# Local attention of a two-layer kernel: value products for four heads at once, output projection on four row tiles

## The edit

A value product now has one half tile's keys and all four heads: the four heads are its moving columns (4 x 96, or 4 x 64), and the four token tiles of a unit lie on the four column tiles. The queries of the second half that belong to the next tile are a product of their own (4 x 32 columns). So the sums have (token tile, channel) on the partitions and (head, token) along the free axis. The output projection follows that layout: its weights are laid out in the prologue once for each head and token tile, and each chunk is projected by 16 products of 32 rows and 128 columns, the four token tiles on the four row tiles and in four PSUM banks, the heads summed one after the other. Waits change with it: a projection of a chunk waits for both chunks of its half, and so does the residual sum; the next norm's first product waits for the second chunk's residual, and its first mean for all four sums.

```diff
-OUT_WEIGHTS = ("a_wo", "g_wo", "l_wo", "r_wo")
+OUT_WEIGHTS = ("a_wo", "g_wo", "r_wo")
...
+        l_wo = sb("l_wo", [P, G, P], F32)
...
+        def by_tile(i, j):
+            return bank(i)[32 * j:32 * j + 32].rearrange("p (h s) -> p h s", h=G)
+        def projected(c):
+            return ps[:, 4 * (c // CB):4 * (c // CB) + 4, c % CB * P:(c % CB + 1) * P]
...
-                dve.wait_ge(s_lin, outputs(u, c))
+                dve.wait_ge(s_lin, outputs(u, c | 1 if u == U_AL else c))
...
-                if bias is None:
+                if u == U_AL:
+                    to = ch(dst, c).rearrange("p (j s) -> p j s", s=P)
+                    ins = nc.vector.tensor_tensor(to, projected(c), to, ALU.add)
+                elif bias is None:
...
+                        if n == 5 and c == 0:
+                            wait_source(pe, n, 1)
                         wait_source(pe, n, c)
...
+                        if n == 5 and c == 1:
+                            pe.wait_ge(s_mid, NC)
                         mm(bank(3 + c), c_("mean"), nsq[:, c - 1]).then_inc(n_var, 1)
...
-                mm(ps[:, 6, 0:2], c_("by_head"), vsb[:, VAT["r_bq"]:VAT["r_bq"] + 2]).then_inc(s_fa, 1)
+                for j in range(4):
+                    for hd in range(G):
+                        ins = mm(ps[32 * j:32 * j + 32, 6, hd * P:(hd + 1) * P], c_("dense")[:, 32 * hd:32 * hd + 32],
+                                 w_("l_wo"))
+                ins.then_inc(s_fa, 1)
+                mm(ps[:, 7, 3 * P:3 * P + 2], c_("by_head"), vsb[:, VAT["r_bq"]:VAT["r_bq"] + 2])
...
+                    st, heads = n % 2, probs_of(n)
+                    opens = g % 2 == 0
                     for j in range(4):
-                        t = 4 * (n % 2) + j
                         for half in range(2):
-                            q0 = t * P + HB * half
-                            q1 = min(q0 + W_L, S)
-                            cut = CH if q0 < CH < q1 else q1
-                            for lo, hi in ((q0, cut), (cut, q1)):
-                                if lo == hi:
-                                    continue
-                                first = g % 2 == 0 and (lo in (0, HB, CH))
-                                for hd in range(G):
-                                    ins = mm(bank(4 + 2 * half + lo // CH)[32 * hd:32 * hd + 32, lo % CH:(hi - 1) % CH + 1],
-                                             vq[HB * half:HB * (half + 1), KT * b + t, g // 2, g % 2],
-                                             probs_of(n)[HB * half:HB * (half + 1), hd,
-                                                            j * W_L + lo - q0:j * W_L + hi - q0], first, False)
+                            rows = slice(HB * half, HB * (half + 1))
+                            lo, w = HB * half, min(W_L, P - HB * half)
+                            mm(by_tile(4 + 2 * half + st, j)[:, :, lo:lo + w],
+                               vq[rows, KT * b + 4 * st + j, g // 2, g % 2], heads[rows, :, j * W_L:j * W_L + w],
+                               opens and (half, st, j) != (1, 1, 0), False)
+                    rows = slice(HB, P)
+                    if opens and st == 0:
+                        mm(by_tile(6, 0)[:, :, 0:WIN_L], qd[rows, T:T + WIN_L], heads[rows, :, 0:WIN_L], False, False)
+                    for j in range(4 - st):
+                        lo = j * W_L + HB
+                        ins = mm(by_tile(7 if j == 3 else 6 + st, (j + 1) % 4)[:, :, 0:WIN_L],
+                                 vq[rows, KT * b + 4 * st + j, g // 2, g % 2], heads[rows, :, lo:lo + WIN_L],
+                                 opens and j == 3, False)
                     ins.then_inc(q["pv"], 1)
...
                 def project(c):
-                    pe.wait_ge(q["o"], was["o"] + divided_up_to(a, c))
-                    mm(bank(c), w_(wo), ch(nums, c)).then_inc(s_lin, 1)
+                    pe.wait_ge(q["o"], was["o"] + divided_up_to(a, c | 1 if a == AL else c))
+                    if a != AL:
+                        mm(bank(c), w_(wo), ch(nums, c)).then_inc(s_lin, 1)
+                        return
+                    for hd in range(G):
+                        for j in range(4):
+                            rows = slice(32 * j, 32 * j + 32)
+                            ins = mm(projected(c)[:, j], l_wo[rows, hd], ch(nums, c)[rows, hd * P:(hd + 1) * P],
+                                     hd == 0, hd == G - 1)
+                    ins.then_inc(s_lin, 1)
```

More of the change, by code:

```diff
@@ L1194, in weight_copies @@
                 dve.wait_ge(s_fa, 5)
-                nc.vector.tensor_copy(rb[:], ps[:, 6, 0:2]).then_inc(s_fb, 1)
+                nc.vector.tensor_copy(l_wo[:], ps[:, 6, :].rearrange("p (h s) -> p h s", h=G)).then_inc(s_fb, 1)
                 dve.wait_ge(s_fa, 6)
+                nc.vector.tensor_copy(rb[:], ps[:, 7, 3 * P:3 * P + 2])
                 for k, name in enumerate(OUT_WEIGHTS):
@@ L1327, in add_odd @@
                     b, g = PASSES[k]
-                    to = half_out[g // 2][:, b * S + HB:(b + 1) * S].rearrange("p (t s) -> p t s", s=HB)
+                    to = half_out[g // 2][:, b * S:(b + 1) * S].rearrange("p (t s) -> p t s", s=HB)[:, :, 0:WIN_L]
                     dve.wait_ge(q["oe"], was["oe"] + k // 2 + 1)
-                    nc.vector.tensor_tensor(to[:, :, 0:W_L - HB],
-                                            two(6)[:, HB:S].rearrange("p (t s) -> p t s", s=HB)[:, :, 0:W_L - HB],
-                                            to[:, :, 0:W_L - HB], ALU.add).then_inc(q["oc"], 1)
+                    nc.vector.tensor_tensor(to, two(6).rearrange("p (t s) -> p t s", s=HB)[:, :, 0:WIN_L], to, ALU.add)\
+                        .then_inc(q["oc"], 1)
                 for n in range(2 * len(PASSES)):
```

## The computation

```python
# 16 query heads of 8 channels, 4 key/value heads, window of 32 tokens
def local_gqa_attn(x, wq, wk, wv, wo):
    q = split_heads(x @ wq, H)
    k = split_heads(x @ wk, KVH)
    v = split_heads(x @ wv, KVH)
    q, k = (rope(q, BASE_L), rope(k, BASE_L))
    q, k = (qk_norm(q), qk_norm(k))
    k, v = (repeat_kv(k), repeat_kv(v))
    i = jnp.arange(x.shape[1])
    diff = i[:, None] - i[None, :]
    mask = (diff >= 0) & (diff < WIN)
    return merge_heads(sdpa(q, k, v, mask)) @ wo
# in the layer: x = x + local_gqa_attn(rmsnorm(x, norm2_w), ...), then a layer norm
```

## Where the time went without the edit

| | before |
|---|---|
| median of 3 runs | 1045.05 us |
| profiled execution, its own time | 1040.65 us |
| its span on the core | 1038.5 us |
| PE busy | 941.5 us (91%), 10552 matmuls |
| PEld busy | 431.6 us (42%), 10552 loads |
| DVE busy | 533.6 us (51%) |
| ACT busy | 540.7 us (52%) |
| chain that ended last | PE 77%, ACT 9%, DVE 5%, issue 3%, DMA 3% |
| instruction queue q8 | 83 packets, 1.36 MB |

### Profiler output for the unedited kernel

How to read it: one execution, slowest core, us unless ns; L and a number is a source line. 1 busy time by engine, 2 the same in 40 slices (tenths; PEclk the granted TensorE clock), 3 DMA queues, 4 the chain that set the end, 5 groups by cost and what they waited for, 6 DMA issues and landing times.

```text
span 1038.5 us, 23939 instructions
## 1 busy us (share of the span) xinstructions
PE 941.5 (91%) x10552; PEld 431.6 (42%) x10552; DVE 533.6 (51%) x870; ACT 540.7 (52%) x767; POOL 146.3 (14%) x164
## 2 busy tenths in 40 slices
PE   7488979899999988868899799998999999999998
PEld 4366743423333335753333344434333333344443
DVE  4356624623333266565456545556666666523554
ACT  6034536589999956443645551236454554555121
POOL 4101020331001003110011040000223233004000
PEclk9789989989999998797999899999999999999999
DMA  7653140010000000000000026400000000001641
GB/s 210 204 144 104 51 169 0 0 43 2 2 2 2 2 1 2 4 4 1 1 0 0 1 62 151 116 1 0 2 2 2 3 2 2 0 1 31 161 127 52
DMA packets 16479, 43.23 MB, mean 42 GB/s; under 512 B 4812, under 2 KB 5260, under 8 KB 14700
## 3 DMA queue, kind: packets, MB, share of 16 engines
q1 hardware_dynamic: 16376, 41.71, 14.6%
HBM read 36.91 MB, written 4.55 MB: 40 GB/s over the span
## 4 chain that ended last, share of the span: by engine, by line
PE 77%; ACT 9%; DVE 5%; issue 3%; DMA 3%; SPq 2%; POOL 0%; DVEq 0%; POOLq 0%
PE ps L1612 76%; ACT nrr L800 1%; ACT nrr L802 1%; DMA stf<-aux 1%; ACT nsq L793 1%; DMA scr_q<-work 1%; ACT work L1072 1%; SPq L578 1%; DVE stf L1580 1%; SPq L572 1%; ACT work L873 0%; ACT nrr L810 0%; DMA stf<-scr_k 0%; ACT nrr L807 0%; DVE mxq L1233 0%
## 5 line engine op out<-in xcount | busy, mean ns | idle before, releaser
L1612 PE MATMUL ps<-rq,stf 32*64 32x512 f32 (+4 forms) x4096 | 206.1, 452 | 14.0 <-issue 11.0
L1612 PE MATMUL ps<-work,vbuf 64*32 64x96 f32 (+6 forms) x3712 | 193.9, 370 | 4.8 <-issue 4.4
L1612 PE MATMUL ps<-hz,wsb 128*128 128x512 f32 (+1 forms) x352 | 157.9, 603 | 5.0 <-ACT nsq L826 2.5
L933 ACT ACTIVATE work<-ps 128x1024 f32<-128x1024 f32 x144 | 139.5, 1022 | 14.3 <-PE ps L1612 10.7
L1612 PEld LDWEIGHTS ps<-rq,stf 32*64 32x64 f32 x4096 | 94.3, 138 | 119.1 <-issue 96.0
L1612 PEld LDWEIGHTS ps<-work,vbuf 64*32 64x32 f32 (+1 forms) x3712 | 69.3, 114 | 115.0 <-issue 65.6
L995 ACT ACTIVATE work<-ps 128x1024 f32<-128x1024 f32 x72 | 73.6, 1024 | 75.7 <-PE ps L1612 75.7
L1612 PEld LDWEIGHTS ps<-hz,wsb 128*128 128x128 f32 (+1 forms) x352 | 61.9, 188 | 82.9 <-issue 69.0
L1314 DVE TENSOR_TENSOR work<-work,csb 128x1024 f32<-128x1024 f32 (+1 forms) x40 | 40.7, 1018 | 97.3 <-ACT work L933 96.8
L1041 ACT ACTIVATE work<-ps 128x512 f32<-128x512 f32 x48 | 28.7, 597 | 117.2 <-PE ps L1612 117.2
L1612 PE MATMUL ps<-work,wsb 128*128 128x512 f32 (+1 forms) x176 | 87.0, 603 | 2.7 <-DVE work L1527 2.7
(11 more groups left out here) (194 smaller groups left out, 1168.5 us busy)
## 6 DMA issues: line engine op xcount, KB each, us to landing
stf<-scr_w SPq DMA_DIRECT2D x32, 256.0 KB, 4.5
stf<-scr_w SPq DMA_DIRECT2D x64, 128.0 KB, 3.4
stf<-scr_k SPq DMA_DIRECT2D x12, 204.0 KB
stf<-scr_q SPq DMA_DIRECT2D x12, 192.0 KB
wsb<-in_w SPq DMA_DIRECT2D x1, 2192.0 KB, 11.0
rq<-in_rq SPq DMA_DIRECT2D x2, 1024.0 KB, 8.2
scr_q<-work SPq DMA_DIRECT2D x6, 256.0 KB, 5.3
scr_k<-work SPq DMA_DIRECT2D x6, 256.0 KB, 5.8
```

The costliest lines, as they stand in the source:

```text
L933: nc.scalar.activation(probs_of(n)[:, 2 * k:2 * k + 2].rearrange("p h s -> p (h s)"), two(slot(2 * n + k)), ACT.Exp, scale=SCALE).then_inc ...
L1612: return nc.tensor.matmul(o, l, r, start=start, stop=stop, skip_group_check=True)
```

## Forecast, written ahead of the run

Instruction supply to TensorE was taken to pace the local attention. The sum was -13 us for the units + 3 us of costs, about -10 us: 1035 us, between 1025 and 1046.

## On the chip

The edit saved 1.3% of the run time.

The changed kernel takes 1031.31 us (median of 20 runs, 1026.33 to 1040.27); the kernel before took 1044.97 us (20 runs, 1036.54 to 1051.9). The ratio is 0.9871, with a 95% interval of 0.9849 to 0.9893: 13.5 us faster, 1.3%. The profiled execution took 1026.41 us, with a span of 1024.3 us.

What follows compares the result with a forecast made beforehand.

Steps and rivals of the forecast that it cites:

- fewer TensorE instructions in the units: Local attention, 16 units of scores, exponentials, mask and values: 264 instructions a unit fall to some 175; 3.6 us becomes 2.4.
- 13 us for the units: Local attention's 16 units: gain taken as 13 us, less than 18 us because half the stage ran at a lower clock.
- 6 us, if only the number of gaps fell: Local attention, TensorE's chain: if only the number of gaps falls, the gain is 5.4 gaps of 1.07 us.
- 18 us, if TensorE's own 2.47 us of matmuls a unit came to bind: Local attention: if instruction supply sets the pace, TensorE's 2.47 us binds instead of 3.6 us, 16 x 1.1 us gained.
- The allowance for the clock: Local attention: half the stage at a granted clock near 0.73, where TensorE fills the time; 13 us taken.
- the mask's 1.759 us: Local attention, VectorE: the mask takes 1.759 us of a unit's about 3.6 us and doesn't bind.
- The projection, 2 to 3 us against: Output projection: 16 small products a chunk instead of one, waiting for both divisions of its half, cost 2 to 3 us.
- The prologue, a cost under 1 us: Prologue weight preparation: sixteen extra products cost under 1 us.
- The feared slow side: Local attention: lower clock throughout makes 2.47 us a unit 4.9 us, about 1068 us; slower by over 2% given 0.05.

Runs made afterwards that it cites:

- 207: The changed kernel with each main value product cut to two heads, about 207 instructions a unit: 1032.34 us, 0.985 of the kernel before.

## Looking back

### Why the prediction was right in direction and size, and where its sum was off

Forecast were 1035 us, 10 us less than before; measured were 1031.31 us, 13.5 us less (11.2 to 15.8).

**Main cause: fewer TensorE instructions in the units, as forecast.** The forecast read the bare "issue" waits of about 1.1 us, one in each unit of about 264 instructions (64 score and 68 value matmuls, each with its weight load), against an instruction queue that moves about 254 instructions a packet, and took them for waits for instructions. The products with four heads at once, put alone into the kernel before, took 9.1 us off (0.9913, 0.9879 to 0.9947). With the new layout kept and each main product cut into four again, the same columns as 271 instructions a unit, the kernel took 1045.27 us, 0.9995 of before, and the waits were back. So the number of instructions (matmuls and their loads together) carries the gain of the products, not the layout. That the waits are for the fetch itself is borne out by the traces: in a row at the full clock they come after every 255 or 256 instructions, with 264 in a unit and with 271 alike, and of 32 such waits in all eight traces 31 end 1.20 to 1.59 us after a packet of the instruction queue has landed.

**The size, 13 us for the units: too high.** The forecast chose 13 us between 6 us, if only the number of gaps fell (5.4 of them; its own counts of instructions give 5.6), and 18 us, if TensorE's own 2.47 us of matmuls a unit came to bind; no row fixed the value. The units from the first exponential to the last sums went from 62.8 to 52.9 us, 10 us less. The allowance for the clock was read from one stretch of 10 us at a granted clock of 0.73 and put at half of the stage, whose mean was 0.80. It was needed, and too small: at a granted clock of 0.50 a unit takes 3.67 us with the new products and took 3.86 us with the old ones (two starts of scores, 429.72 and 433.58 us), so almost nothing is won there. At the full clock a unit falls from about 3.6 us to 2.1 us where nothing waits, below the 2.47 us that the forecast called TensorE's own. It doesn't stay there: VectorE, which the forecast judged by the mask's 1.759 us alone and said doesn't bind, now does. With its mask, the next group's keys and the added halves it is busy 13.26 of 16 us, and six units in that part took 2.56 us each on the mean (starts of scores at 430.17 and 445.52 us).

**The projection, 2 to 3 us against: about right.** The stretch from the last sums to the next layer took 20.1 us before and 22.8 us after, 2.7 us more; over all eight traces it is 2.4 us on the mean, and with the old projection put back into the changed kernel alone it fell by 1.4 us. The row that the forecast estimated it from gives the products' time, and that did not change: TensorE is busy 5.8 us with them in both forms. What grew is its wait for the divisions, 1.9 us before and 4.8 us after. The forecast named that wait (a chunk now waits for both divisions of its half) but had no price for it, so the size is in part luck. The times can't tell the two forms apart: they differ by 1.8 us, within the intervals.

**The prologue, a cost under 1 us: the step that failed.** The forecast counted sixteen extra products as a small cost. Put alone into the kernel before, the changed prologue took 4.3 us off (0.9959, 0.9928 to 0.999). So the total came out 3.5 us better than forecast although the units gave 3 us less: two misses in opposite directions, and that the sum lies so near is in part luck. The single parts leave about 2 us of the 13.5 unplaced, within their intervals. What the prologue changes is open; from 60 to 85 us the granted clock was 0.86 to 0.93 in the three traces with the old prologue and 1.00 in the five with the new one, which may be a part of it.

**The feared slow side, the low clock through the whole stage at 4.9 us a unit: mis-sized.** At the lower level a unit of the changed kernel took 3.67 us. With the old products and that level for most of the stage, a unit took about 3.6 us (132 executed matmuls, 304 and 279 of them in 8 us) and the stage 62.2 us. The forecast doubled the 2.47 us with the clock. But scores alone went from 1.31 to 2.27 us and the new values from 0.88 to 1.53 us, 1.7 times.

### What to carry to other kernels

Where TensorE's chain shows bare "issue" waits at a steady distance, count its instructions between them and hold them against the packets of the instruction queue. If they agree, merge small products, even when their columns stay the same: 271 instructions a unit cost 64.4 us for the stage, 207 cost 53.1 and 176 cost 52.9, so here it was enough to get under the pace. Look at the granted clock first: in stretches wholly at the lower level there was no such wait and almost no gain.

### What the runs showed of the hardware

The instruction queue moved 1.36 MB in 83 packets, 16.4 KB each. Between 437 and 464 us of the kernel before, at the full clock, there was one gap in TensorE's work for each of them, after every 255 or 256 executed matmuls and loads; up to 449 us the gaps in the chain were 1.07 to 1.37 us long, and each ended 1.29 to 1.50 us after a packet had landed. The Trainium skill (Runtime: NRT & Kernel Launch, section Instruction fetch mechanics) says that instructions come in blocks of 16 KiB, 256 instructions, and that the cost of passing a block's end is mostly hidden; the trace agrees on the block, and not on the second point for these short products.

At the lower clock level (0.53 granted in 428 to 436 us) the same program shows no such gaps: in one piece of the chain of the kernel before, TensorE runs through 352 recorded matmuls in 10.03 us without a wait; the gap after it comes as the clock is back at 1.00 (436 to 444 us).

```profile
427.77 10.03 PE ps L1612 x352
437.81 1.28 issue
```

So a stage with the old products took 61.9 to 62.8 us in three traces, at mean granted clocks of 0.80, 0.67 and 0.61. With the new products it took 52.9 us at 0.74 and 49.7 us at 0.86. The clock fell to the lower level at 407.7 us of the changed kernel; in the 8 us before, TensorE was busy 4.99 us.
